# Two key tiles per attention block, local x tiles turned on TensorE, x and w1 loads on GpSimd's queue

### What is the reference?

```python
def _quantize(w):
    gamma = jnp.mean(jnp.abs(w))
    return jnp.clip(jnp.round(w / (gamma + EPS)), -1.0, 1.0)
def _bitlinear(x, w):
    return jnp.matmul(x, _quantize(w).T)
...
        ks = max(0, start - window_size // 2)   # local: blocks of 1024, 512 back
        s = jnp.einsum('bhqd,bhkd->bhqk', qb, kb) * scale
        s = jnp.where(qi >= ki, s, -jnp.inf)
        outs.append(jnp.einsum('bhqk,bhkd->bhqd', jax.nn.softmax(s, axis=-1), vb))
...
    out = jnp.concatenate([out_local, out_global], axis=1)   # 30 + 2 heads, rope on q and k
    return jnp.einsum('blp,hp->blh', out, Wo) + bo
...
    hidden = jax.nn.sigmoid(_bitlinear(x, w1)) * _bitlinear(x, w2)    # 2048 -> 5632
    return _bitlinear(hidden, w3)
...
x = x + _layernorm(_L0_attn_ref(_layernorm(x, axis=-1), Wq, Wk, Wv, Wo, bo), axis=-1)
x = x + _layernorm(_L0_ffn_ref(_layernorm(x, axis=-1), w1, w2, w3), axis=-1)
```

### What does the change do?

A block is now two steps: four score matmuls, the block's projection products, then the eight value and denominator matmuls of the block before. The projections are one list for all pairs, spread evenly over the blocks up to the sixth block of the last pair; the global run of a pair comes ahead of its local runs. Five projection groups are made before the first block instead of eight. The 12 local x tiles are turned by TensorE transposes, which ScalarE copies from PSUM; the others still go by the transposing DMA. Two x tiles are loaded ahead of the constants, and GpSimd's queue holds the weights until the second (the global pair's until the sixth) x tile is there. The later x loads and the w1 loads of the attention are issued from GpSimd's queue instead of SyncE's. Only |w1| is summed in the attention; all 44 tiles of |w2| are summed beside the up projection with w1 (30 before). Behind the attention: the global heads are normalised when their last run ends, the transposes of the second norm's output come one row tile later, the shift of the first norm moves from ScalarE's pass over x to the last norm, and the first w3 tiles are quantised earlier.

```diff
+    names = [("v", 0, 0), ("k", 0, 0), ("q", 0, 0), ("k", 0, 1), ("v", 0, 1)]
+    nbefore = len(names)
+    names += [("q", 15, 0), ("kg", -2, 0), ("vg", -2, 0), ("q", 0, 1), ("k", 0, 2),
+              ("v", 0, 2), ("q", 15, 1), ("kg", -1, 0), ("vg", -1, 0),
+              ("kg", 0, 0), ("vg", 0, 0)]
+    for p in range(1, NPAIR):
+        names += [("q", p, 0), ("k", p, 0), ("v", p, 0), ("k", p, 1), ("v", p, 1),
+                  ("q", p, 1), ("k", p, 2), ("v", p, 2)]
+        if p < NBLK:
+            names += [("kg", p, 0), ("vg", p, 0)]
+    groups = [Group(k, p, part, i) for i, (k, p, part) in enumerate(names)]
+    before, rest = groups[:nbefore], groups[nbefore:]
+
+
+    points = [(0.0, 0.0)] + [(base[p] + 2.2, 10.0 * p + 6.0) for p in range(1, 14)]
+    points.append((base[14] + 6.0, float(len(rest))))
+
+    def made(b):
+        for (b0, g0), (b1, g1) in zip(points, points[1:]):
+            if b <= b1:
+                return g0 + (g1 - g0) * (b - b0) / (b1 - b0)
+        return float(len(rest))
+
...
-            at += [(0, "stat", 0), (3, "norm", 0), (4, "stat", 1), (6, "norm", 1),
-                   (7, "stat", 2), (9, "norm", 2), (10, "stat", 3), (12, "norm", 3)]
-            at += [(16, "stat", 4), (19, "norm", 4), (20, "stat", 5), (22, "norm", 5),
-                   (23, "stat", 6), (24, "norm", 6), (25, "stat", 7), (27, "norm", 7)]
-        elif p < 13:
+            for i in range(4):
+                at += [(2 * i, "stat", i), (2 * i + 2, "norm", i)]
+        if p < 13:
             t = 4 * p + 4
-            at += [(12, "stat", t), (15, "norm", t), (16, "stat", t + 1),
-                   (18, "norm", t + 1), (20, "stat", t + 2), (22, "norm", t + 2),
-                   (24, "stat", t + 3), (26, "norm", t + 3)]
+            at += [(9, "stat", t), (11, "norm", t), (11, "stat", t + 1),
+                   (13, "norm", t + 1), (13, "stat", t + 2), (15, "norm", t + 2),
+                   (15, "stat", t + 3), (17, "norm", t + 3)]
         if p:
-            for i in ((1, 4, 7, 10) if p < 14 else (1, 4, 7, 10, 14, 18)):
-                if na < NFC + NABS2:
+            for i in ((4, 6, 8) if p < 5 or p > 12 else (4, 5, 6, 8)):
+                if na < NFC:
                     at.append((i, "abs", na))
                     na += 1
...
+    for i in range(na, NFC):
+        back.setdefault(base[14] + 10 + i - na, []).append(("abs", i))
...
-            def values(s):
...
+            def values(*block):
+                for s in block:
+                    n, p, kt = s.n, s.p, s.kt
...
-                i.then_inc(*t_av.up(n))
...
+                i.then_inc(*t_av.up(n // 2))
...
-            for i, g in enumerate(BEFORE):
-                if i in (0, 2):
-                    t.wait_ge(*m_l[0].at(4 * (i // 2) + 2))
-                    t.wait_ge(*m_l[1].at(4 * (i // 2) + 3))
-                for dc in range(NDC):
-                    product(g, dc)
-            t.wait_ge(*m_l[0].at(10))
-            t.wait_ge(*m_l[1].at(11))
-            for p in range(NPAIR):
-                for n in range(BASE[p], BASE[p + 1]):
+            for tt in range(12):
+                t.wait_ge(*v_ln.at(("xlt", "l", tt)))
+                if tt >= 2:
+                    t.wait_ge(*a_tr.at(("l", tt - 2)))
+                for k in range(16):
+                    i = t.transpose(pS16[tt % 2][:, k * 128:(k + 1) * 128],
+                                    PXLT[tt % 2][:, k * 128:(k + 1) * 128], IDE[:])
+                i.then_inc(*t_tr.up(("l", tt)))
+                if tt == 5:
+                    t.wait_ge(*a_tr.at(("l", 3)))
+                    for g in BEFORE[:2]:
+                        for dc in range(NDC):
+                            product(g, dc)
+                if tt >= 9:
+                    t.wait_ge(*a_tr.at(("l", 7)))
+                    for dc in range(NDC):
+                        product(BEFORE[tt - 7], dc)
+            for b in range(NBLOCK):
+                if b == 0:
+                    t.wait_ge(*a_tr.at(("l", 11)))
+                for n in (2 * b, 2 * b + 1):
                     scores(STEPS[n])
-                    if n >= LAG:
-                        values(STEPS[n - LAG])
-                    for k in range(*SHARE[n]):
-                        product(SLOT[p][k // 16], k % 16)
-            for n in range(NSTEP - LAG, NSTEP):
-                values(STEPS[n])
+                for k in range(*SHARE[b]):
+                    product(REST[k // 16], k % 16)
+                if b:
+                    values(STEPS[2 * b - 2], STEPS[2 * b - 1])
+            values(STEPS[-2], STEPS[-1])
...
-                if tc == 1:
-                    t.wait_ge(*a_gam.at(0))
-                if tc:
-                    transposes2(tc - 1)
+                    if hs == 0 and tc >= 2:
+                        if tc == 2:
+                            t.wait_ge(*a_gam.at(0))
+                        transposes2(tc - 2)
...
-            for tt in range(12):
-                v.wait_ge(*l_p[tt % 4].at(tt))
-                stat(pstage[tt % 4], tt % 2, ("l", tt))
-                if tt >= 2:
-                    v.wait_ge(*m_l[tt % 2].at(tt - 2))
-                norm(pstage[tt % 4], tt % 2, PXLT[tt % 2], ("l", tt))
...
+            for tt in range(13):
+                if tt < 12:
+                    v.wait_ge(*l_p[tt % 4].at(tt))
+                    stat(pstage[tt % 4], tt % 2, ("l", tt))
+                if tt:
+                    if tt >= 3:
+                        v.wait_ge(*t_tr.at(("l", tt - 3)))
+                    norm(pstage[(tt - 1) % 4], (tt - 1) % 2, PXLT[(tt - 1) % 2], ("l", tt - 1))
+                if tt in (7, 11, 12):
+                    rope(BEFORE[{7: 1, 11: 2, 12: 3}[tt]])
+            for b in range(NITER):
+                if 0 < b <= NBLOCK:
+                    for s in STEPS[2 * b - 2:2 * b]:
+                        if s.masked:
+                            mask(s)
+                for r, p, qc in ended(b):
+                    leave(r, p, qc)
+                for r, p, qc in ended(b - 2):
+                    if r == LASTG.get(qc):
+                        v.wait_ge(*a_den.at(("g", qc)))
+                        v.tensor_tensor(attn(15, qc), GAO(qc), REC, ALU.mult).then_inc(
+                            *v_nrm.up(("g", qc)))
...
-            for i in range(4):
-                quant3(i)
+                if n == 86:
+                    quant3(0)
+                    quant3(1)
+            quant3(2)
             for th in range(2):
                 hidden(2 * NFC - 1, th)
+            quant3(3)
...
+            def turn_local(tt):
+                a.wait_ge(*t_tr.at(("l", tt)))
+                a.activation(xa3[:, :, tt * 128:(tt + 1) * 128],
+                             pS16[tt % 2].rearrange("p (d t) -> p d t", d=16),
+                             AF.Copy).then_inc(*a_tr.up(("l", tt)))
+
+            for tt in range(13):
+                if tt < 12:
+                    rstd(tt % 2, ("l", tt))
+                if tt:
+                    turn_local(tt - 1)
+                if tt == 6:
+                    value(BEFORE[0])
...
+            g.wait_ge(*l_p[1].at(1))
             for k in (2, 1, 0):
                 pair_weight(k, 0)
+            g.wait_ge(*l_p[1].at(5))
...
-                    src = (d_w2 if x >= NFC else d_w1).ap()[x % NFC, :, :]
-                y.dma_start(stage[q % 2], src).then_inc(*l_s[q % 2].up(q, 16))
+                    src = d_w1.ap()[x, :, :]
+                g.dma_start(stage[q % 2], src).then_inc(*l_s[q % 2].up(q, 16))
+
+            for tt in (8, 9):
+                g.wait_ge(*v_ln.at(("xlt", "l", tt)))
+                sload(tt - 8)
...
+                    after(h)
+                for kind, x in BACK.get(b, []):
+                    if kind == "norm":
+                        g.wait_ge(*v_ln.at(("xlt", "g", x)))
+                        sload(PLACE["stat", x] + 2)
+                    elif kind == "abs":
+                        g.wait_ge(*v_abs.at(x))
+                        sload(PLACE["abs", x] + 2)
+            g.wait_ge(*t_prj.at(REST[-1]))
+            for i in range(4, 8):
+                g.dma_start(wo_t(i), d_wo.ap()[i, :, :]).then_inc(*l_wo.up(None, 16))
+            g.wait_ge(*t_av.at(RUNS[LASTG[1]][2]))
+            for i in range(8, 16):
+                g.dma_start(wo_t(i), d_wo.ap()[i, :, :]).then_inc(
+                    *l_wo.up("all" if i == 15 else None, 16))
+
+
...
+            pload(0)
+            pload(1)
             for dst, src in ((BIA[:, 0:24], d_bl.ap()), (BIA[:, 24:152], d_bg.ap()),
-                             (IDE[:], d_id.ap()), (TRI[:], d_msk.ap()),
-                             (CL(0, 1536), d_cl.ap()), (SL(0, 1536), d_sl.ap())):
+                             (IDE[:], d_id.ap()), (TRI[:], d_msk.ap())):
                 y.dma_start(dst, src).then_inc(*l_c.up("all", 16))
-            for tt in range(1, 4):
-                pload(tt)
-            for tt in range(12):
+            pload(2)
+            pload(3)
```

(179 more changed lines are left out.)

145 lines of the change are left out of this document (39 added, 106 removed).

### Where does the old version spend its time?

One profiled execution on the slowest core, in us unless ns is written; L12 is line 12 of the kernel. 1 busy time (PEld: TensorE's weight loads), 2 busy tenths in 40 slices (PEclk: granted clock), 3 DMA queues, 4 the chain that ended last, 5 costly groups with the idle time before them and its releaser, 6 DMA issues.

```text
span 2169.0 us, 29041 instructions; the slowest of 8 cores (2151.5 to 2169.0 us)
## 1 busy us (share of the span) xinstructions
PE 1983.1 (91%) x9878; PEld 786.5 (36%) x9878; DVE 1315.4 (61%) x1808; ACT 654.6 (30%) x884; POOL 50.3 (2%) x96
## 2 busy tenths in 40 slices
PE   0578899999999999999688899999999999899998
PEld 0222233333333333333134444444444444344443
DVE  3565667776777777774335555553688885344646
ACT  0023455555555555555434421111100000000000
POOL 0000000000000000000100000000000000000000
PEclk9889899999999999999799999999999999999999
DMA  9865779888888888885834498777589994447726
GB/s 211 229 154 142 194 181 214 203 208 209 210 210 227 204 220 213 220 201 139 176 118 175 154 334 284 286 284 268 211 308 319 325 315 157 169 138 250 260 72 212
DMA packets 259102, 466.47 MB, mean 215 GB/s; under 512 B 182672, under 2 KB 182928, under 8 KB 218896
## 3 DMA queue, kind: packets, MB, share of 16 engines
q1 hardware_dynamic: 248400, 427.38, 63.8%
q0 software_dynamic: 10560, 37.23, 9.5%
HBM read 437.69 MB, written 16.78 MB: 210 GB/s over the span
## 4 chain that ended last, share of the span: by engine, by line
PE 77%; DVE 7%; DMA 6%; ACT 4%; issue 3%; SPq 3%; DVEq 0%; ACTq 0%
PE pG L461 11%; PE pT L461 11%; PE pSA L581 7%; PE pSB L581 7%; PE pAV L498 5%; PE pAV L581 4%; PE pT L581 4%; PE pG L581 4%; PE pDN L581 4%; PE pDN L502 3%; DMA AUX<-w_t 3%; PE pSA L601 3%; PE pSB L601 3%; PE pSA L481 3%; PE pSB L481 2%
## 5 line engine op out<-in xcount | busy, mean ns | idle before, releaser
L461 PE MATMUL pG<-XA,WQS 128*128 128x512 bf16 x1008 | 268.3, 396 | 81.2 <-DMA XA<-AB 78.5
L934 ACT ACTIVATE MID<-pSA,BIA 128x1024 bf16<-128x1024 f32 x212 | 222.6, 1050 | 208.6 <-PE pSA L481 208.3
L934 ACT ACTIVATE MID<-pSB,BIA 128x1024 bf16<-128x1024 f32 (+1 forms) x212 | 208.9, 985 | 216.9 <-PE pSB L481 215.8
L461 PE MATMUL pT<-XA,WQS 128*128 128x512 bf16 x944 | 241.9, 383 | 0.0
L461 PEld LDWEIGHTS pG<-XA,WQS 128*128 128x128 bf16 x1008 | 87.9, 100 | 240.3 <-issue 166.8
L662 DVE TENSOR_REDUCE AS<-XA 128x1 f32<-128x2048 f32 x74 | 168.2, 2279 | 0.0
L581 PE MATMUL pSA<-MID,WQS 128*128 128x512 bf16 x736 | 165.1, 383 | 2.1 <-DVE SM L760 2.1
L502 PE MATMUL pDN<-MID,ONB 128*64 128x512 bf16 (+2 forms) x848 | 155.9, 363 | 0.0
L581 PE MATMUL pSB<-MID,WQS 128*128 128x512 bf16 x672 | 148.6, 379 | 0.0
L741 DVE TENSOR_SCALAR WQS<-AUX 128x2048 bf16<-128x2048 int16 x99 | 68.7, 694 | 130.6 <-PE pSA L581 33.2
L498 PE MATMUL pAV<-MID 128*64 128x512 bf16 (+1 forms) x600 | 113.6, 374 | 29.0 <-DVE AB L681 12.4
(11 more groups left out here) (224 smaller groups left out, 2629.9 us busy)
## 6 DMA issues: line engine op xcount, KB each, us to landing
XA<-w_t SPq DMA_DIRECT2D x137, 1024.0 KB, 9.6
XS<-w_t SPq DMA_DIRECT2D x76, 1024.0 KB, 7.2
AUX<-w_t SPq DMA_DIRECT2D x51, 1024.0 KB, 6.6
XS<-x_glob SPq DMA_DIRECT2D x28, 1024.0 KB, 7.1
AUX<-x_glob SPq DMA_DIRECT2D x28, 1024.0 KB, 6.3
WQS<-wk_t POOLq DMA_DIRECT2D x16, 512.0 KB, 8.2
AB<-x_glob SPq DMA_DIRECT2D x8, 1024.0 KB, 4.9
r<-AB SPq DMA_DIRECT2D x8, 1024.0 KB, 3.9
```

Of the source, the lines that this page charges most:

```text
L461: i = t.matmul(pF[g.index % 2], w[:, dc * 128:(dc + 1) * 128], x, start=(dc == 0), stop=(dc == NDC - 1))
L934: a.activation(EX3(n)[:, :, s.o:512], pS3[n % 2][:, :, s.o:512], AF.Exp, bias=(bg_c if s.p == 15 else bl_c)(s.qc, s.kt), scale=0.125).then ...
```

### What were the times without the change?

| stretch of the span, us | what runs | PE busy, us | DVE busy, us | granted clock | DMA share |
|---|---|---|---|---|---|
| 0 to 60 | first x tiles, tables, weights | 0.00 | 21.71 | 1.00 | 0.90, 0.97 |
| 60 to 140 | local x tiles, first projections | 53.89 | 50.20 | 0.79, 0.83 | 0.93, 0.49 |
| 140 to 300 | first pair | 130.85 | 92.23 | 0.83 to 0.96 | 0.66 to 0.73 |
| 300 to 950 | attention | 643.15 | 467.16 | 1.00 | 0.85 |
| 950 to 1050 | last pairs | 93.82 | 55.74 | 0.84 to 1.00 | 0.18 to 0.81 |
| 1080 to 1250 | output projection, first up products | 148.00 | 81.36 | 0.87 to 1.00 | 0.40 to 0.46 |
| 1250 to 1750 | up projections | 500.00 | 325.40 | 1.00 | 0.82 |
| 1800 to 2100 | product with w3 | 290.91 | 133.86 | 0.95, 1.00 | 0.39, 0.53 |
| 2100 to 2169 | its end, last norm, stores | 58.93 | 41.38 | 0.95 | 0.63 |

### Faster or slower?

New time over old: 1.1054, so slower.

The changed kernel takes 2404.17 us (median of 4 runs, 2396.67 to 2619.93) against 2174.95 us before: a ratio of 1.1054, 95% interval 1.1016 to 1.1092, so slower by 10.5%. The profiled execution took 2396.67 us, 2395.1 us of it on its slowest core. The forecast was 2065 us and faster. In most kernels some executions run slow, at a lower clock on at least one die: times are medians over all executions, ratios leave the slow ones out, and for the kernel with the weights held, where two of four were slow, the times of the other two are given.

The account below looks back on a forecast made before the run. TensorE was taken to set the attention's pace, the loads the first score's. Blocks 62 + head 35 + output projection 12 + third product 5 - up projection 2 = 112 us, so about 2065 us, between 2015 and 2115.

Parts of the forecast that it names:

- its rival: Attention: x, w1 and pair weights in one GpSimd queue arrive late, TensorE waits 9 us in 14 pairs; 2190 us, no own chance.
- A chance of 0.02 for slower: Whole kernel: the chance given to slower by over 2%, beside 0.92 for faster by over 2% and 0.06 for within 2%.
- the gain of the blocks: Attention: two key tiles per block mean fewer changes of work on TensorE, about 0.16 us off each of 424 steps; 62 us counted.
- The gain of the head: Head: local x tiles turned on TensorE bring the first score near 95 us, bound by the loads; 35 us gained.
- The cost per change: Attention, TensorE: each change between scores, values and products costs about 0.11 us, three per step before, three per two steps after.
- The 12 us at the output projection: Output projection: TensorE busy 13.59 of 30 us; global heads normalised earlier, 12 of 16 weight tiles still late; 12 us gained.
- The start of the third product: Start of the third product: 5 us gained.
- their fourteen more sums: Up projection: fourteen more |w2| sums move in, where DVE and DMA have room; 2 us lost.

### Why was the prediction wrong?

**The main cause.** The x loads moved to GpSimd's queue start half a microsecond after the transposing DMA of the tile just normalised, which stays in SyncE's queue; before, they stood behind it in one queue. Side by side the transpose takes 13.4 to 13.6 us on odd cores and 8.0 to 8.1 on even ones (medians between 300 and 950 us), not 4.3 to 4.5. One buffer holds the normalised tile, so four transposes and normalisations of about 15 us follow each other, some 60 us of chain per pair that the schedule had packed into six blocks, or 24 us. From the first score to the last denominators the slowest core needs 1225.6 us, where before it was 965.3; all else together became 34 us shorter. With these loads (and those of w1) put back on SyncE's queue the changed kernel took 2185.76 instead of 2404.17 us, and held in GpSimd's queue until the transpose had landed, 2192.81. The old kernel with nothing but its loads moved to GpSimd's queue took 2488.27 us.

| kernel | time, us | x transpose to landing, median us, even / odd cores |
|---|---|---|
| before | 2174.95 | 4.3 to 4.5 / 4.3 to 4.4 |
| before, loads on GpSimd's queue | 2488.27 | 8.0 to 8.2 / 13.0 to 13.5 |
| changed | 2404.17 | 8.0 to 8.1 / 13.4 to 13.6 |
| changed, x loads held until the transpose landed | 2192.81 | 4.4 to 4.9 / 4.4 to 5.3 |
| changed, loads on ScalarE's and SyncE's queues | 2197.05 | 8.6 to 8.9 / 8.9 to 9.1 |
| changed, loads on SyncE's queue | 2185.76 | 4.4 to 4.5 / 4.4 |

**Why the odd cores set the time.** The doubling alone cost little here; the step to 13.5 us did the harm. A transpose of 8 us makes a chain of 4 x 9.5 = 38 us, which a pair of 55 us can nearly carry: the even cores ended at 2148.4 to 2174.7 us, no later than those of the kernel with all loads on SyncE's queue (2154.4 to 2182.0), and with ScalarE's queue, at 8.6 to 9.1 us on every core, the kernel took 2197.05 us. At 13.5 us the chain alone is 60 us. In the changed kernel without w1 work, core 7's first transposes of two pairs in a row lie at 576.66 and 654.80 us: 78 us per pair, of which the four transposes, with the normalisations between them, take 56, against 61 us per pair before.

**The step that failed.** The prediction costed the move of the loads as free in the likeliest case, and as late arrivals for VectorE in its rival, with 2190 us. It has terms for who issues a load and when it lands, and none for what else is in flight when it starts. The trace of before gave the hint: DMA engines 0.85 busy in the attention, and each x load issued 1.9 us behind a transpose in the same queue (629.70 and 631.60 us). The rival had the right direction and queue, but not the mechanism: between 300 and 900 us VectorE waited 152.7 us on core 7 for transposes, and no wait for an x load shows. A chance of 0.02 for slower was far too small. A second step failed behind it: the gain of the blocks was costed as if TensorE set the pace in the shorter pair too, and with the w1 work in place it does not.

**The gain of the two-tile blocks was there, and hidden.** The prediction took 0.16 us off each step, 62 us in all. With DMA out of the way (loads on SyncE's queue, weights held, no w1 work) a pair takes 55.4 us instead of 60.95 (541.81 to 602.76 us before, between the issues of two pairs' query weights): 5.5 us for each of 14 pairs, 78 us. That kernel took 2043.55 us, with 44 loads and sums less to do; in the kernel before, TensorE lost only 6.4 of 650 us to waits in the attention, so the missing work can explain little of the gain. The cost per change is there too: eleven products are followed by values after 2.48 us, which is 0.10 more than 11 x 0.216, and a pair of denominators by scores after 0.31 us, 0.09 more, with three such changes per block of two steps. So the mechanism was right and the size a little low. But it comes only without the w1 work: with the loads on SyncE's queue, the weights held and that work in place, eleven pairs took 61.1 us each (263.20 to 935.05 us), as in the kernel before (60.8, 297.58 to 966.38).

**The gain of the head was there as well.** The first score came at 86.81 us where 95 were forecast and 122.53 were measured before. But 35.7 us earlier there is a start, not an end: the chain of the global tiles then ran at 10 to 16 us per transpose from the first pair on (core 7).

**The smaller terms.** The 12 us at the output projection were read from the wrong stretch. From 1050 to 1080 us, where TensorE was busy for 13.59 of 30 us, the kernel before is still in its last pair: the last denominators start at 1087.8 us and the output projection at 1096.1. The idle time there holds one wait of 14.51 us for VectorE, which sits behind the sum of a weight tile that has not landed. The change takes that wait away, but TensorE then waits 21.3 us for the output projection's weights (15 to 23 us in the other forms of the changed kernel), so from the last denominators to the first up product it needs 151 us, against 141 before. The start of the third product gained 6 us (a wait of 7.1 us became 0.8) where 5 were counted, and the up projections, with their fourteen more sums, took 613.3 us from their first product to their last, against 613.2: nothing lost, where 2 were counted.

**Two more costs of the new order, not foreseen.** Spread evenly, the projections of a pair let its three weight loads go just when the fourth transpose is under way; that one then takes 10 to 27 us even with the x loads on SyncE's queue. Held back until it has landed, the kernel took 2104.16 and 2110.40 us instead of 2185.76: about 78 us. And two w1 loads in a row come due behind it, for which VectorE waits in order with masks and ropes behind: without the w1 work another 50 to 64 us (2185.76 to 2136.18, about 2107 to 2043.55). What of this is the wait for the loads and what VectorE's time for the sums was not told apart. With both DMA collisions out of the way and all work done, the change is thus worth about 62 us (2169.46 to 2107), of 112 forecast. They do not come from the blocks of the middle pairs: 34 us were won before these eleven pairs begin, and 35 behind them, where the last denominators start 86.5 us after their end instead of 121.4.

**The clock took its share.** With TensorE's waits its granted clock is lower: 0.87 on core 7 between 300 and 950 us, 1.00 before. With the loads on SyncE's queue, after a wait of 9.42 us the weight loads of a projection follow each other every 0.43 us, the lower of the two levels (1.2 GHz), against 0.216 us per product at the higher.

**What stays open.** Why a load beside a transpose stretches it at all, and why odd cores suffer more, with GpSimd's queue only. With ScalarE's queue beside the transposes all cores have 8.6 to 9.1 us, and there most of the added time lies in SyncE's issue of the transpose (5.6 to 5.8 us instead of 1.9 to 2.0), so the two queues need not act in the same way. Which part of GpSimd's way of starting a load makes the other 4 us on odd cores was not tried.

### What carries over to other kernels?

Before a transfer moves to another queue, look in the trace at what it was queued behind: here one queue had kept the loads off a transposing DMA that others wait for. A load that frees nothing early is better started when the short transfer that somebody waits for has landed; here one wait did as much as moving the queue back. And when a gain on the busiest engine is forecast, check each chain that must fit into the shorter period, such as four transposes through one buffer, at the durations it will have beside the other traffic.

### What did the hardware show that was not expected?

- A transposing DMA of 128 x 2048 bf16 is fragile: 4.3 us with the next load behind it in its own queue, 8 to 9 us beside a 1 MB load of a second queue, 13.5 us on odd cores when that queue is GpSimd's, and 10 to 27 us beside three weight loads. Meanwhile the DMA engines showed 0.83 busy at 150 GB/s, so a high busy share did not mean bytes moved. The Trainium skill, "DMA: Bandwidth & Descriptors", section "Queues, rings and completion order", says that each DMA engine takes turns between the queues that have work, packet by packet. The runs fit that in so far as a load in a second queue stretches the transpose (4.4 to 8.0 us and more), but no run shows it to be the cause, and nothing there tells odd cores from even ones.
- The same page, "Issuing engines are not separate DMA queues", says that transfers started by ScalarE, SyncE or GpSimd end up on the same 16 engines and interleave. The runs agree that transfers of two engines get in each other's way (4.4 us when held apart, 8.0 and 13.5 us together), but the starting engine did make a difference here: ScalarE's queue and GpSimd's differed by 4 us per transpose on odd cores.
